# Order of the last AV products and the last transposes in a two-layer attention kernel

### What does this kernel compute?

```python
# layer 0, x is (4, 256, 32, 32), n = 1024 positions
S = softmax(einsum('bcn,bcm->bnm', Wb @ x, Wc @ x))
x = gamma * einsum('bcm,bnm->bcn', Wd @ x, S) + x
# layer 1, 4 heads of 64 channels
hn = group_norm(x, 32 groups)
q, k, v = (w @ hn + b for w, b in ((wq, bq), (wk, bk), (wv, bv)))
attn = softmax(einsum('bhdq,bhdk->bhqk', q, k) * 64 ** -0.5)
out = einsum('bhqk,bhdk->bhdq', attn, v)
return x + (wp @ out + bp)
```

### What was edited?

In the last image, the AV quarters of steps 30 and 31 are emitted ahead of the transposes of tiles 30 and 31 (before, only that of step 31 was). The left half of the last AV product is split in two: its first eight matmuls (key blocks 0 to 3) stand before the transposes of tile 31, the other eight behind them. Its left 256 columns come from tiles 28 and 29 alone, so the left half now waits for the splits up to tile 29 and only the right half for all of them. No instruction is added but one wait.

```diff
+            def side_values(side, part=0, parts=1):
+
+                if part == 0:
+
+                    pe.wait_ge(pt_split, SPLIT_CREDIT + 2 * (T1_BASE + T1_IMAGE * IMAGES - 2 * (1 - side)))
+                group(plan_epilogue, EPILOGUE_AV[side], [
+                    (v_st[:, b, HEADS - 1, :, :].rearrange("p v d -> p (v d)"), src[:, 1, b, col(side, SIDE)])
+                    for b in range(NT) for src in (pt_hi, pt_lo)], slice(0, SIDE), part, parts)
+
             def image1(i):
                 plan, t1 = plan1(i), T1_BASE + T1_IMAGE * i
                 for s in range(T1_IMAGE):
...
+                    groups_first = plan.last and s >= T1_IMAGE - 2
+                    if groups_first:
+                        run_groups(plan, STEPS1[s], i, t1)
                     if plan.last and s == T1_IMAGE - 1:
-                        run_groups(plan, STEPS1[s], i, t1)
+                        side_values(0, 0, 2)
                     transpose_tile(t1, s, plan.last)
-                    if not (plan.first and s == 0) and not (plan.last and s == T1_IMAGE - 1):
+                    if not (plan.first and s == 0) and not groups_first:
                         run_groups(plan, STEPS1[s], i, t1)
...
-            pe.wait_ge(pt_split, SPLIT_CREDIT + 2 * (T1_BASE + T1_IMAGE * IMAGES))
-            for side, name in enumerate(EPILOGUE_AV):
-                group(plan_epilogue, name, [
-                    (v_st[:, b, HEADS - 1, :, :].rearrange("p v d -> p (v d)"), src[:, 1, b, col(side, SIDE)])
-                    for b in range(NT) for src in (pt_hi, pt_lo)], slice(0, SIDE))
+            side_values(0, 1, 2)
+            side_values(1)
             pe.wait_ge(o_split, FREE_CREDIT + 4 * IMAGES - 1)
```

### What did one profiled run look like?

The page is one execution under the profiler, slowest core; times in us unless marked ns, Lnnn a source line. Parts: engine busy times, 40 slices in busy tenths (PEclk is TensorE's granted clock), DMA queues, the critical chain, the costliest instruction groups (busy, mean ns, idle before and its releaser), DMA issues.

```text
span 717.0 us, 11953 instructions
## 1 busy us (share of the span) xinstructions
PE 702.8 (98%) x3924; PEld 597.0 (83%) x3924; DVE 537.0 (75%) x878; ACT 454.7 (63%) x820; POOL 229.2 (32%) x214
## 2 busy tenths in 40 slices
PE   7999999999999999999999999999999999999996
PEld 6888888888888887878888888888887888888886
DVE  3565465456547728999888899888889888889994
ACT  4552254145226507789777789777778878778882
POOL 0120021012013303365333456333356423334440
PEclk9999999999999999999999999999999999999999
DMA  8000210040030175500257210256401165301010
GB/s 277 2 2 30 89 57 15 29 132 0 34 126 16 51 171 137 143 0 1 75 139 181 78 55 6 68 139 148 117 17 41 44 143 126 100 15 45 16 45 30
DMA packets 29101, 52.74 MB, mean 74 GB/s; under 512 B 3456, under 2 KB 5760, under 8 KB 29056
## 3 DMA queue, kind: packets, MB, share of 16 engines
q1 hardware_dynamic: 29056, 52.19, 26.3%
HBM read 18.62 MB, written 8.39 MB: 38 GB/s over the span
## 4 chain that ended last, share of the span: by engine, by line
PE 88%; DVE 4%; ACT 3%; issue 2%; DMA 1%; SPq 0%; ACTq 0%; DVEq 0%
PE acc L1096 45%; PE scores L1096 26%; PE trans L1130 18%; DVE negmax L778 2%; DMA w_later<-in_wlater 1%; DVE pt_lo L796 1%; ACT prob L585 1%; ACT pt_hi L595 1%; DVE o_sum L999 0%; ACT o_sum L699 0%; ACT h_hi L643 0%; DVE gn_sqdev L832 0%; DVE rsum L783 0%; SPq L385 0%; SPq L380 0%
## 5 line engine op out<-in xcount | busy, mean ns | idle before, releaser
L505 POOL TENSOR_SCALAR prob<-prob,rsum 128x1024 f32<-128x1024 f32 x159 | 179.2, 1127 | 469.1 <-DVE rsum L783 469.1
L595 ACT ACTIVATE pt_hi<-trans 128x512 fp32r<-128x512 f32 x320 | 174.8, 595 | 129.2 <-PE trans L1130 126.7
L778 DVE TENSOR_REDUCE negmax<-scores 128x1 f32<-128x1024 f32 x160 | 194.2, 1214 | 45.6 <-PE scores L1096 44.0
L796 DVE TENSOR_TENSOR pt_lo<-trans,pt_hi 128x512 fp32r<-128x512 f32 x320 | 204.5, 680 | 9.3 <-ACT pt_hi L595 9.0
L585 ACT ACTIVATE prob<-scores,negmax 128x1024 f32<-128x1024 f32 x160 | 179.1, 1120 | 30.1 <-DVE negmax L778 28.5
L1130 PEld LDWEIGHTS trans<-ident,prob 128*128 128x128 f32 x1280 | 147.0, 140 | 32.2 <-DVE pt_lo L796 5.1
L1130 PE MATMUL trans<-ident,prob 128*128 128x128 f32 x1280 | 168.7, 274 | 3.8 <-DVE pt_lo L796 3.2
L1096 PE MATMUL scores<-k_st,q_st 128*128 128x512 f32 x512 | 137.8, 391 | 0.0
L1096 PEld LDWEIGHTS scores<-k_st,q_st 128*128 128x128 f32 x512 | 95.9, 188 | 20.8 <-ACT prob L585 0.2
L1096 PE MATMUL acc<-pt_hi,v_st 128*128 128x512 f32 (+1 forms) x264 | 108.0, 410 | 1.8 <-DVE pt_lo L796 1.8
L1096 PE MATMUL acc<-pt_lo,v_st 128*128 128x512 f32 (+1 forms) x264 | 102.4, 389 | 0.0
(11 more groups left out here) (121 smaller groups left out, 893.9 us busy)
## 6 DMA issues: line engine op xcount, KB each, us to landing
k_st<-qk SPq DMA_DIRECT2D x64, 256.0 KB, 4.8
q_st<-qk SPq DMA_DIRECT2D x64, 128.0 KB, 2.4
x_raw<-in_x SPq DMA_DIRECT2D x8, 512.0 KB, 6.9
y_out<-in_x SPq DMA_DIRECT2D x16, 256.0 KB, 3.9
y_scratch<-y_out SPq DMA_DIRECT2D x16, 256.0 KB, 2.0
y_in<-y_scratch SPq DMA_DIRECT2D x4, 1024.0 KB, 7.5
y_res<-y_scratch SPq DMA_DIRECT2D x16, 256.0 KB, 3.8
out<-y_res SPq DMA_DIRECT2D x16, 256.0 KB, 2.0
```

Of the source, the lines that this page charges most:

```text
L505: nc.gpsimd.tensor_scalar(p, p, rsum[:, t % 2:t % 2 + 1], 1.0, ALU.mult, ALU.mult)\
L595: nc.scalar.activation(pt_block(pt_hi, (t // 4) % 2, t, h), trans[:, h, :].rearrange("p (j n) -> p j n", n=P), ACT.Copy).then_inc(pt_high, 1)
L778: nc.vector.tensor_reduce(negmax[:, t % 2:t % 2 + 1], scores[:, t % 2, :], AX_X, ALU.max, negate=True).then_inc(max_ready, 1)
L796: nc.vector.tensor_tensor(pt_block(pt_lo, slot, t, h), trans[:, h, :].rearrange("p (j n) -> p j n", n=P), pt_block(pt_hi, slot, t, h).bitc ...
```

### How long did it take before?

| | |
|---|---|
| median of 3 runs | 717.78 us (716.76 to 717.90) |
| profiled execution | 718.75 us, span 717.0 us |
| TensorE matmul busy | 702.8 us (98%) |
| VectorE busy | 537.0 us (75%) |
| ScalarE busy | 454.7 us (63%) |
| chain that ended last | PE 88%, DVE 4%, ACT 3% |

### What happened to the run time?

The edit hardly moved the run time (-0.4%).

| | before | after |
|---|---|---|
| median, 6 runs each | 717.04 us (715.43 to 717.90) | 714.24 us (713.17 to 714.54) |
| ratio to before | | 0.996, 95% interval 0.9944 to 0.9976 |
| span of the profiled execution | 717.0 us | 712.5 us |
| TensorE matmul busy | 702.8 us | 699.5 us |
| mean granted TensorE clock, profiled | 0.995 | 0.999 |

The changed kernel is 2.8 us faster. One execution of it in experiment 6 took 872.69 us at a mean granted clock of 0.753; it is in that experiment's median (714.17 us, and 714.11 us without it) and in what is taken from it, but in no count or ratio. The two profiled spans differ by more, 4.5 us, of which 0.86 us arise before the change acts. All starts are best read from one point that the change doesn't touch: the start of the scores of the last tile (four matmuls, the last `scores` group of TensorE).

A forecast was written before the change was run, and what follows sets the result against it. It took TensorE's order and then a wait to bound the program's end. About 2 us from 16 matmuls moved from behind the wait and 1.8 from the clock make a 3.8 us gain: 714.1 us, range 713.2 to 715.9.

The forecast's parts named there:

- Transposes stay put: TensorE, last image: tile 30's transposes start at about 698.65 us, as before, tile 31's near 701.6 instead of 701.45.
- The remaining wait: TensorE behind tile 31's transposes: eight left-half matmuls fill 0.95 us, some 0.65 us stay idle; last split ends at 704.2.
- Placement: Last AV product: 16 matmuls instead of 32 stand behind the wait for the last split, gaining about 2 us.
- Clock: Last AV product: TensorE stays at 2.4 GHz with idle time cut to a third, gaining 1.8 us; otherwise 715.6 us.
- The way to no gain: Tile 31's transposes come at half clock, late by 2 us; the split sets the end at 717.9; within 0.2% got 0.05.

The follow-up runs named there:

- experiment 6: The changed kernel as it is, run again in more executions beside the kernel before: 714.17 us, ratio 0.9966 (0.9951 to 0.9981).

### Why was the prediction right in its time and only partly in its sum?

The main cause of the measured gain, 717.04 to 714.24 us, is the left half of the last AV product. It needs only the splits up to tile 29, but waited for those of tiles 30 and 31, so that all 32 matmuls of the product stood behind 1.85 us of TensorE idle time. With that one wait changed and every order left as it was, the kernel took 713.91 us (ratio 0.9964, 0.9947 to 0.9981), as fast as the whole change. The other part, the AV quarters put ahead of the transposes, would have brought a good part of the same gain by itself: with the quarters moved and the left half's wait left as it was, the kernel took 715.04 us (ratio 0.9979, 0.9966 to 0.9992). The two do not add up, since both shorten the same idle time.

**Forecast: 714.1 us, from 717.78. Measured: 714.24 us.** The time lies in the range. The gain, however, was forecast as 3.7 us (3.8 in the sum, which gives 714.0; the last 0.1 has no term) and measured as 2.8. The kernel before had a median of 717.78 us in the three runs that the forecast started from and of 717.04 us in six. The start was too high and the gain too large by nearly as much, so it is partly luck that the time came out within 0.14 us.

**Transposes stay put: right.** The forecast let four AV matmuls slide into the 0.73 us of idle time ahead of tile 30's transposes and put four more and eight of the left half ahead of tile 31's, with no delay to either but 0.15 us. In the profile the transposes of tile 30 start 3.63 us behind the last scores (the start of TensorE's last score matmuls, which the change doesn't touch) instead of 3.60, those of tile 31 6.47 instead of 6.45. Ahead of tile 30 the moved matmuls fill idle time; ahead of tile 31 the eight of the left half (8 x 0.119 = 0.95 us) take the place of the four AV matmuls that left (0.93 us).

**The remaining wait: right in size, its reason only in part.** 0.65 us of idle time were forecast and 0.62 measured. TensorE resumes 9.08 us behind the last scores instead of 9.33, so 0.25 us earlier, where the forecast had 0.13. It said that ScalarE and VectorE would do the sum of the previous head inside the wait and no longer ahead of the last split. The sum still runs ahead of that split, but VectorE starts it 6.44 us behind the last scores instead of 7.37, since only four of its AV matmuls are left behind tile 30's transposes. So the last split no longer waits for the sum but for ScalarE's rounding of the tile (0.61 us of VectorE idle time).

**Placement: right in mechanism, a little small.** About 2 us were forecast for the 16 matmuls taken from behind the wait. The stretch from the last scores to the last output addition, the tail, took 18.57 us before and 14.91 after. With the 1.85 us of idle time filled by 15 AV matmuls whose result nobody reads, the clock stayed up in the profiled execution and the tail took 17.09 us. So 17.09 - 14.91 = 2.18 us are placement. Of these 4.11 - 2.20 = 1.91 are the 16 matmuls and 0.25 is the earlier end of the split; the last 0.02 lie in the steps behind. With eight of the moved matmuls put back behind the wait, the tail grew by 0.94 us, against 8 x 0.119 = 0.95 worked out, but the median only to 714.62 us.

**Clock: the term that was mis-sized.** The forecast took the 1.8 us between 5.59 us and 3.8 us for the 32 matmuls as a gain of every execution. Two things were wrong with it. First, its size: 32 matmuls at full clock behind the same wait take 4.11 us, not 3.8. The second starts 0.22 us behind the first instead of 0.12, and the stretch runs to the end of the last one, 0.28 us behind its start. So 1.48 us are won. Second and above all, how often: the low clock is an event of part of the executions. In 34 of 52 executions of the kernel before the mean granted clock was 0.998 or less, with a median of 717.6 us; the other 18 had a median of 715.5 us. With the idle time filled by the 15 AV matmuls 3 of 12 had such a low clock, with it overfilled by 15 fp32 matmuls (3.35 us long) 5 of 12, and with the whole change 4 of 17.

Those that are left include the start of the program, where the clock was down between 14 and 22 us in three of the eight profiles. The profile before has both falls and a mean of 0.995. In the two comparisons 7 of 52 executions of the kernel before had a mean of 0.995 or less, and none of the 71 of the changed kernel and the variants, of which 17 (24%) were at 0.998 or less. By an estimate from these counts, which takes the fall at the start as independent and as frequent everywhere, the fall at the end came in 54% of the executions of the kernel before (1 - 0.76 x 0.46 = 65%, which is 34 of 52), and both together in 0.24 x 0.54 = 13%, which is 7 of 52. So the wait cost 0.54 x 1.48 = 0.8 us on average. The forecast read its clock term from an execution of a kind that is one in seven or eight.

That the clock's part is tied to the wait, and not chance, rests on those counts and on the profiles. The median with the wait filled moved by 0.78 us in an interval that includes zero (0.9977 to 1.0003), so the size of this part is less sure than that of placement. The tie is no fixed rule either: with the quarters moved alone and with eight matmuls put back, 1.48 and 1.57 us of idle time were left and 3 of 23 executions had a low clock. Both kernels also lack the 0.73 us of idle time ahead of tile 30's transposes, so whether the length of the last wait or the two waits together make the difference wasn't tried.

**The fall itself.** Before the change TensorE idled 0.73 us and then 1.85 us within seven microseconds, and the granted clock went from 1.00 to 0.51 half a microsecond after it resumed. The Trainium skill, "TensorE: Matmul & The Clock Gate", Part 1, What's actually happening, says that the gate follows recent activity and that the same kernel shows a different number of matmuls at the lower clock from run to run. The counts above agree: one kernel had mean clocks from 0.994 to 1.000. The same page, section "Wait — 56ns, not 53.3ns?", has back-to-back matmuls start N / 1.2 GHz apart at the lower clock and N / 2.4 GHz plus about 2.5 ns at the upper. For 256 columns an estimate by these figures is 213 ns and 109 ns: the trace agrees at the lower clock (704.90, 705.11, 705.33, 705.54 us), and at the upper it shows 119 to 120 ns, so the measurement decides there.

**The way to no gain didn't come.** It would have been tile 31's transposes at half clock behind eight extra matmuls; the granted clock was 1.00 from 700.0 to 703.2 us.

**What stays open.** Placement of 2.18 us and 0.8 us for the clock make 3.0 us, but the averages of all executions, 717.02 us (52) and 714.29 us (17), are 2.73 us apart. At a mean clock of 0.999 or more the kernel before has a median of 715.5 us and the changed one 714.1, which is 1.5 us and not 2.18. The kernel with the left half's wait alone changed has 713.8 (5 executions) although its tail is 0.27 us longer, and the one with eight matmuls put back 714.4 although its tail is 0.94 us longer. So the changed kernel seems to lose some 0.5 us ahead of the tail, by an estimate from these figures. In both of its profiled executions the last scores start at 694.1 us, in the three profiles of other kernels that kept the clock throughout at 693.3 to 693.6. The difference is there in the first 16 us, where the later weights land: ScalarE's first rounding of a product behind them starts at 14.01 and 14.13 us against 12.99, 13.38 and 13.52. But the other profiles have 13.53, 14.28 and 14.64 us there, so a late start is not the changed kernel's alone. Whether the loss is scatter of the loads or comes with the longer program wasn't tried.

### What carries over to other kernels?

When a product is split into halves so that a chain can start early, give each half its own wait: here the left half waited for two tiles that it never reads, and with that one number changed the kernel took 713.91 us, against 714.24 with the whole change. Price it as the matmuls moved out from behind the wait times their spacing (0.119 us each here), and check that idle time on the engine in question is really there to be filled. A stretch at the lower clock in one profile is to be weighed with how often it occurs: compare the mean granted clock of all timed executions before its full cost goes into a sum.

### What was not expected of the hardware?

- After idle times of 1.48 and 1.57 us the clock held in the profiles, and 3 of 23 executions of those two kernels had a mean clock of 0.998 or less; after 0.73 and then 1.85 us it was 34 of 52. A small difference in idle time goes with a large one in how often the clock falls. Yet near 15 us both profiled executions of the changed kernel kept the clock behind 2.18 and 2.16 us of idle time, while it fell behind 1.97 us in the kernel before, behind 2.21 us with the left half's wait alone changed and behind 2.68 us with the wait filled by AV matmuls.
- A 128-column matmul with fp32 operands on both sides, put into the last wait as a filler, was executed as two instructions (30 for 15) and took 3.35 / 15 = 0.22 us, nearly twice an AV matmul of 256 columns in the rounded fp32 format (0.119 us).
- The scatter of whole executions, 715 to 719 us for one kernel, shows in the profiles mainly in two places: the clock at the end, and the first 20 us, where the 12 matmuls behind the first rounded product took 4.58 us in one profile and 2.98 us in another.
